# Experts and late weights in smaller transfers, and v as the stationary operand with the norm on turned heads

### What does this kernel compute?

```python
# x: (4, 512, 512)
def cell(h, x):                                   # scanned over 512 steps
    gi = x @ W_ih + b_ih; gh = h @ W_hh + b_hh
    r = sigmoid(i_r + h_r); z = sigmoid(i_z + h_z); n = tanh(i_n + r * h_n)
    return (1 - z) * n + z * h
# attention on the scanned states: 8 heads, two softmaxes each
attn = attn[:, :nh] - attn[:, nh:] * lmbda        # causal, softmaxed before
out = attn @ v                                    # 64 features a head
o = out in groups of 8 features
o = o * rsqrt(mean(o * o, -1) + EPS) * (1 - L_INIT)
x = x + o @ wo.T
# depthwise causal convolution over 4 steps, then per token:
y = sum over the 4 best of 32 experts of w_e * (rd @ Ud_e.T @ Cd_e.T) + shared expert
#   g = silu(rg @ Ug_e.T @ Cg_e.T); u = ru @ Uu_e.T @ Cu_e.T; rd = g * u @ Rd.T
x = x + y
```

### What was edited?

In the scan an expert is loaded in three pieces (each a factor with what it multiplies, in a new order in DRAM) and stored in three. The late weights (`stage`, `smalls`, `attn_w`), three transfers before the scan until now, become 31 pieces, two to every block of 32 steps.

In attention v is the stationary operand, so that the heads come out turned (features on partitions) and are no longer transposed. ScalarE copies four units at a time, unscaled. The softmax's row sums go into the norm instead: the mean squares come from a matmul with a group matrix, with the squared sums times EPS added by another; the reciprocal root is spread over the features by a third. VectorE multiplies it in, one column block at a time, and Wo runs with k outermost.

```diff
 for u in range(UE):
-    sp.dma_start(est[:, u, :], a["experts"][u]).then_inc(ex_ld[u], 16)
+    for n in range(3):
+        load_expert(u, n)
     sp.sem_inc(ex_st[u], 16)
-sp.dma_start(stage[:], a["stage"]).then_inc(small_loaded, 16)
-sp.dma_start(smalls[:], a["smalls"]).then_inc(small_loaded, 16)
-sp.dma_start(wT[:].rearrange("p k n -> p (k n)"), a["attn_w"]).then_inc(ws_ld, 16)
...
+def load_late(n):
+    if n < 3:
+        at = slice(n * STAGE // 3, (n + 1) * STAGE // 3)
+        sp.dma_start(stage[:, at], a["stage"][:, at]).then_inc(small_loaded, 16)
+    elif n < 7:
...
+    elif n < 31:
+        at = slice((n - 7) * WT_AT, (n - 6) * WT_AT)
+        sp.dma_start(wT_flat[:, at], a["attn_w"][:, at]).then_inc(ws_ld, 16)
+
+def pass_experts(it):
+    for q in range(NE * UE):
+        u, n = divmod(q, NE)
+        sp.wait_ge(ex_pc, it * (NE * UE) + (q + 3))
+        if n == 2:
+            load_late(it * UE + u)
         else:
...
+            piece, e = EX_PIECE[n], UE * it + u
+            sp.dma_start(comb_d[e][:, OUT_PIECE[piece]], ecomb[:, u, OUT_PIECE[piece]]).then_inc(ex_st[u], 16)
+            if e + UE < E:
+                load_expert(e + UE, piece)
...
 # TensorE, attention: weighing
-    if u >= 2:
-        pe.wait_ge(O_ok, b * NU + u - 1)
-    for hf in range(2):
-        for kb in range(i + 1):
-            last = mmul(K[6 + u % 2][:, hf * DH:(hf + 1) * DH], DT[:, u % 2, hf, kb * P:(kb + 1) * P],
-                        vv[:, kb, c * P + hf * DH:c * P + (hf + 1) * DH], start=kb == 0, stop=kb == i)
+    if c == 0 and i >= 2:
+        pe.wait_ge(O_ok, b * QT + i - 1)
+    for kb in range(i + 1):
+        for hf in range(2):
+            last = mmul(K[6 + i % 2][64 * hf:64 * hf + 64, c * P:(c + 1) * P], vv[:, kb, c * P + hf * DH:c * P + (hf + 1) * DH],
+                        DT[:, u % 2, hf, kb * P:(kb + 1) * P], start=kb == 0, stop=kb == i, tile_position=(0, 64 * hf))
...
 # TensorE, after the units
-for n in range(4):
+project(b + 1, 0)
+pe.wait_ge(s2_ok, (b + 1) * NU)
+pe.wait_ge(sq_p, (b + 1) * (QT - 1))
+pe.wait_ge(sq_d, b + 1)
+for i in range(QT):
+    mmul(K[4][:, (i % 2) * P:(i % 2 + 1) * P], sums2[:, i, :], eps_id, start=i == 0, stop=False)
+for par in range(2):
+    for c in range(KD):
+        last = mmul(K[4][32 * c:32 * c + 32, 0:2 * P], in_group[:, par, :], osq[:, c, par * 2 * P:(par + 1) * 2 * P],
+                    start=False, stop=par == 1, tile_position=(0, 32 * c))
+last.then_inc(ms_pe, 1)
+for n in range(1, 4):
...
-pe.wait_ge(on_ok, b + 1)
-for i in range(QT):
-    for k in range(KD):
-        last = tr(K[i][:, k * P:(k + 1) * P], osb[:, i, k * P:(k + 1) * P], ident[:])
-    last.then_inc(oT_pe, 1)
...
-for c in range(KD):
-    for k in range(KD):
-        last = mmul(K[4 + c][:], wT[:, k, 5 * D + c * P:5 * D + (c + 1) * P], oT[:, k, :], start=k == 0, stop=k == KD - 1)
-    last.then_inc(x2_pe, 1)
+pe.wait_ge(rn_ok, b + 1)
+for par in range(2):
+    for c in range(KD):
+        last = mmul(K[c][:, par * 2 * P:(par + 1) * 2 * P], of_group[32 * c:32 * c + 32, par, :],
+                    rsq[32 * c:32 * c + 32, :], start=True, stop=True, tile_position=(32 * c, 0))
+last.then_inc(rb_pe, 1)
+for k, c in WO:                                  # k outermost
+    if c == 0:
+        pe.wait_ge(oT_d, b * KD + OT_AT.index(k) + 1)
+    last = mmul(K[4 + c][:], wT[:, k, 5 * D + c * P:5 * D + (c + 1) * P], oT[:, k, :], start=k == OT_AT[0], stop=k == OT_AT[-1])
+    if k == OT_AT[-1]:
+        last.then_inc(x2_pe, 1)
...
 # ScalarE: heads of four units at once
+    act.wait_ge(PV_ok, b * NU + (i + 1) * 4)
+    cp(osT[:, :, i * P:(i + 1) * P], like(K[6 + i % 2][:], osT[:, :, i * P:(i + 1) * P])).then_inc(O_ok, 1)
...
 # VectorE: the norm
-lk(v.tensor_tensor(osq[:], osb[:], osb[:], ALU.mult))
-lk(v.tensor_reduce(msq[:], osq[:].rearrange("p i (n e) -> p i n e", e=8), AX.X, ALU.add))
-v.tensor_scalar(msq[:], msq[:], 1.0 / 8, EPS, ALU.mult, ALU.add).then_inc(ms_ok, 1)
+v.tensor_tensor(osq[:, :, last_tile], osT[:, :, last_tile], osT[:, :, last_tile], ALU.mult).then_inc(sq_d, 1)
...
-for i in range(QT):
-    last = v.scalar_tensor_tensor(osb[:, i, :].rearrange("p (n e) -> p n e", e=8), ...
...
+for n, c in enumerate(OT_AT):
+    dve.wait_ge(rb_pe, b + 1)
+    v.tensor_tensor(oT[:, c, :], osT[:, c, :], K[c][:], ALU.mult).then_inc(oT_d, 1)
```

More of the change, by code:

```diff
@@ L88, in build @@
         ones_row = keep(P)
+        eps_id = keep(P)
+        in_group = keep(2, 32)
+        of_group = keep(2, P)
         smalls = keep(SMALL)
@@ L130, in build @@
         assert cv.at <= top, (cv.at, top)
+        of_group4 = Carver(top)(4, 2 * P).rearrange("p j (n f) -> p j n f", n=2)
         st_sU = stage[:, 0:3 * RANK].rearrange("p (n m) -> p n m", m=RANK)
@@ L145, in build @@
         at_o = ca.at
-        osb = ca(QT, D)
+        osT = ca(KD, T)
         xrT = ca(KD, T)
@@ L150, in build @@
         stat = ca(4, 16)
-        msq = ca(QT, 64)
-        rsq = ca(QT, 64)
-        nwt = ca(QT, 64)
+        rsq = ca(QT * 64)
+        nwt = Carver(at_dm)(QT * 64)
+        osq = x2T[:, :, 3:3 + T]
+        sums2 = ca(QT, P)
         assert ca.at <= top, (ca.at, top)
-        osq = Carver(at_dt)(QT, D)
         shh = Carver(at_dm)(SFP // P, T)
@@ L229, in build @@
         pair = lambda n: [sem(f"{n}_{u}") for u in range(2)]
-        ex_ld, ex_st = pair("expert_loaded"), pair("expert_stored")
+        ex_ld = [[sem(f"expert_loaded_{u}_{n}") for n in range(3)] for u in range(2)]
+        ex_st = pair("expert_stored")
         ex_p, ex_pc = sem("expert_product"), sem("expert_copied")
@@ L251, in build @@
         x2_d = sem("x2_with_x")
-        ms_ok, rs_ok, on_ok = sem("mean_squares"), sem("rsqrt"), sem("normed")
-        oT_pe, oT_a, oT_d = sem("o_transposed"), sem("oT_act"), sem("oT_dve")
+        s2_ok, sq_p, sq_d = sem("row_sums_squared"), sem("squares_pool"), sem("squares_dve")
+        ms_pe, rs_ok, rn_ok = sem("mean_squares"), sem("square_root"), sem("norm_known")
+        rb_pe, oT_d = sem("norm_spread"), sem("oT_normed")
         x2_pe, y_ok = sem("wo_product"), sem("conv_done")
@@ L282, in build @@
         NPJ = 20
+        OT_AT = (0, 1, 2, 3)
+        WO = [(k, c) for k in OT_AT for c in range(KD)]
         BY_ACT = (0, 1, 2, 3, 4, 5, 9, 11, 13, 15, 17, 19)
@@ L299, in build @@
         EX_W = (FF, FF, D // 2, D // 2)
-        EX_U = (0, 1, 2, 2)
-        EX_C = (3 * RANK, 3 * RANK + FF, 3 * RANK + 2 * FF, 3 * RANK + 2 * FF + D // 2)
+        EX_PIECE = (0, 1, 2, 2)
+        EX_U = (0, RANK + FF, 2 * (RANK + FF), 2 * (RANK + FF))
+        EX_C = (RANK, 2 * RANK + FF, 3 * RANK + 2 * FF, 3 * RANK + 2 * FF + D // 2)
+        IN_PIECE = (slice(0, RANK + FF), slice(RANK + FF, 2 * (RANK + FF)), slice(2 * (RANK + FF), EIN))
+        OUT_PIECE = (slice(0, FFP), slice(FFP, 2 * FFP), slice(2 * FFP, EW))
+        STORED = 3 * 16
         EX_O = (0, FFP, 2 * FFP, 2 * FFP + D // 2)
@@ L320, in _, with load_expert @@
             sp.dma_start(lam[0:1, 0:32], a["lambdas"]).then_inc(lam_ld, 16)
-            one_of = lambda ap: ap.rearrange("o p m -> (o p) m")
-            ex_v = a["experts"].rearrange("(i u) p m -> u i p m", u=UE)
+            def load_expert(e, n):
+                sp.dma_start(est[:, e % UE, IN_PIECE[n]], a["experts"][e][:, IN_PIECE[n]]).then_inc(ex_ld[e % UE][n], 16)
             for u in range(UE):
-                sp.dma_start(est[:, u, :], a["experts"][u]).then_inc(ex_ld[u], 16)
+                for n in range(3):
+                    load_expert(u, n)
@@ L325, in _ @@
                 sp.sem_inc(ex_st[u], 16)
-            sp.dma_start(stage[:], a["stage"]).then_inc(small_loaded, 16)
-            sp.dma_start(smalls[:], a["smalls"]).then_inc(small_loaded, 16)
-            sp.dma_start(wT[:].rearrange("p k n -> p (k n)"), a["attn_w"]).then_inc(ws_ld, 16)
[L329 to L338, removed]
-                    else:
-                        sp.dma_start(one_of(cd_v[u, bass.ds(it, 1)]), ecomb[:, u, :]).then_inc(ex_st[u], 16)
-                        sp.dma_start(est[:, u, :], one_of(ex_v[u, bass.ds(it + 1, 1)])).then_inc(ex_ld[u], 16)
@@ L343, in _ @@
[L343 to L349, removed]
+            SM_AT, WT_AT = SMALL // 4, 6 * KD * D // 24
+            wT_flat = wT[:].rearrange("p k n -> p (k n)")
+            def load_late(n):
[3 more added lines that the diff above has]
+                elif n < 7:
+                    at = slice((n - 3) * SM_AT, (n - 2) * SM_AT)
+                    sp.dma_start(smalls[:, at], a["smalls"][:, at]).then_inc(small_loaded, 16)
+                elif n < 31:
+                    at = slice((n - 7) * WT_AT, (n - 6) * WT_AT)
+                    sp.dma_start(wT_flat[:, at], a["attn_w"][:, at]).then_inc(ws_ld, 16)
@@ L350, in _ @@
+            for it in range(NT):
+                if it < NT - 2:
+                    sp.wait_ge(gi_pe, (it + 1) * NC)
+                    load_x(a["x_blocks"][it + 2], it % 2)
+                pass_experts(it)
             for b in range(B):
@@ L364, in _ @@
```

(102 more changed lines are left out.)

### What does the profiler show before the change?

The page is one execution under the profiler, slowest core; times in us unless marked ns, Lnnn a source line. Parts: engine busy times, 40 slices in busy tenths (PEclk is TensorE's granted clock), DMA queues, the critical chain, the costliest instruction groups (busy, mean ns, idle before and its releaser), DMA issues.

```text
span 3151.2 us, 140799 instructions
## 1 busy us (share of the span) xinstructions
PE 2856.7 (91%) x61664; PEld 2152.5 (68%) x61664; DVE 1715.1 (54%) x7258; ACT 1124.7 (36%) x5068; POOL 595.2 (19%) x2298
## 2 busy tenths in 40 slices
PE   7999999999999999999999998998989987599990
PEld 6888887888888888887887645445445454477770
DVE  4666666666666666666666616336255264622226
ACT  3343343343333333333434325133142251144430
POOL 1222222222222222222222200000000000156650
PEclk9999999999999999999999998978989978799995
DMA  5101101010010101001010000000000000388878
GB/s 231 45 23 35 37 23 45 27 45 23 27 45 23 45 27 45 24 26 45 23 42 23 34 1 1 20 14 1 34 1 21 14 1 7 111 316 317 310 248 310
DMA packets 52569, 211.81 MB, mean 67 GB/s; under 512 B 7026, under 2 KB 9106, under 8 KB 49042
## 3 DMA queue, kind: packets, MB, share of 16 engines
q1 hardware_dynamic: 36242, 157.04, 13.9%
q0 software_dynamic: 13440, 41.98, 3.8%
q10 hardware_dynamic: 2304, 4.20, 0.3%
HBM read 146.56 MB, written 56.62 MB: 64 GB/s over the span
## 4 chain that ended last, share of the span: by engine, by line
PE 48%; DVE 27%; ACT 10%; issue 7%; DMA 4%; POOL 4%; POOLq 0%; SPq 0%; DVEq 0%; ACTq 0%
PE banks L506 17%; PE banks L593 9%; DVE arena L1001 4%; ACT arena L802 3%; PE banks L755 3%; POOL arena L424 3%; ACT arena L809 3%; DVE arena L1009 3%; DVE arena L1023 3%; PE banks L624 3%; DVE arena L1005 3%; DVE arena L1012 2%; DVE arena L1016 2%; DVE arena L1010 2%; PE banks L512 2%
## 5 line engine op out<-in xcount | busy, mean ns | idle before, releaser
L506 PE MATMUL banks<-arena 128*4 128x128 f32 x49152 | 1542.1, 273 | 60.2 <-issue 18.1
L506 PEld LDWEIGHTS banks<-arena 128*4 128x4 f32 x49152 | 1228.6, 87 | 343.1 <-DVE arena L1023 179.3
L1001 DVE STREAM_TRANSPOSE arena<-banks 128x128 f32<-128x128 f32 x512 | 163.5, 319 | 405.0 <-PE banks L506 405.0
L802 ACT ACTIVATE arena<-arena 128x16 f32<-128x16 f32 x512 | 116.3, 227 | 724.2 <-DVE arena L1005 724.2
L512 PE MATMUL banks<-arena 128*32 128x128 f32 (+2 forms) x7208 | 337.2, 296 | 18.2 <-issue 10.4
L785 ACT ACTIVATE arena<-banks 128x512 f32<-128x512 f32 (+5 forms) x457 | 194.4, 431 | 299.7 <-PE banks L637 83.1
L593 PE MATMUL banks<-arena 128*128 128x512 f32 x640 | 279.6, 595 | 1.4 <-POOL arena L426 1.4
L422 POOL TENSOR_TENSOR arena<-arena 128x8 f32<-128x8 f32 x512 | 108.2, 211 | 656.5 <-ACT arena L802 633.0
L512 PEld LDWEIGHTS banks<-arena 128*32 128x32 f32 x7208 | 214.5, 111 | 21.4 <-issue 19.8
L593 PEld LDWEIGHTS banks<-arena 128*128 128x128 f32 x640 | 121.7, 191 | 152.5 <-issue 152.5
L426 POOL COPY arena<-arena 128x16 f32<-128x16 f32 x512 | 109.7, 214 | 393.7 <-DVE arena L1023 393.7
(11 more groups left out here) (187 smaller groups left out, 3646.7 us busy)
## 6 DMA issues: line engine op xcount, KB each, us to landing
arena<-comb_d SPq DMA_DIRECT2D x96, 640.0 KB, 6.8
arena<-experts_dram SPq DMA_DIRECT2D x32, 800.0 KB, 6.3
comb_d<-arena SPq DMA_DIRECT2D x32, 640.0 KB, 3.8
arena<-y_d SPq DMA_DIRECT2D x16, 1024.0 KB, 8.7
arena<-attn_w_dram SPq DMA_DIRECT2D x1, 6144.0 KB, 33.3
arena<-x_blocks_dram SPq DMA_DIRECT2D x16, 256.0 KB, 6.5
arena<-x_columns_dram SPq DMA_DIRECT2D x4, 1024.0 KB, 5.9
shx_d<-arena POOLq DMA_DIRECT2D x4, 1024.0 KB, 4.7
```

The lines of the kernel that those rows point to most:

```text
L506: last = mmul(group(n, j), h[:, u % 2, k // 2, :, 1].rearrange("p (b q) -> p b q", q=2)[:, :, k % 2], grouped(whh[:, k, n * D:(n + 1) * D] ...
L802: av(sig1[:, :, 2], pre1, ACT.Sigmoid).then_inc(A_in, 1)
L1001: v.transpose(turned1[:].rearrange("p f b q -> p f q b"), in_chunks(K[0])).then_inc(turned_1, 1)
```

### How long did it take before?

| what | value |
|---|---|
| time, median of 3 | 3153.43 us (3152.78 to 3159.9) |
| profiled execution | 3153.05 us, span 3151.2 us |
| TensorE busy | 2856.7 us, 91% |
| VectorE, ScalarE, GpSimd busy | 54%, 36%, 19% |
| mean granted TensorE clock | 0.95 |
| scan | about 28 to 1809 us |
| attention, four batches | about 1809 to 2720 us |

### What did the forecast say?

It took TensorE's short matmuls and a chain through all engines to bound the scan, and TensorE also to limit attention's shorter units. 3153.4 - 18 (scan) - 22 (v) + 18 (Wo, norm) = 3131 us, between 3105 and 3158.

### Faster or slower?

Run time went down by 0.85%.

The changed kernel takes 3126.34 us (median of five, 3122.21 to 3134.67) against 3153.43 us; the ratio is 0.9915, with an interval of 0.9889 to 0.9942. The profiled execution spans 3120.5 us against 3151.2 us, 30.7 us less.

What follows compares the result with a forecast made beforehand.

Steps and rivals of the forecast that it cites:

- The scan, forecast as 18 us off: GRU scan: expert bursts a third as long should end before TensorE runs dry; 18 us off, start included.
- stalls behind bursts: GRU scan: TensorE stands still about 1.15 us behind two thirds of thirty 1,440 KB bursts, some 23 us.
- the start of the scan: Start of the scan: late weights no longer come all at once; perhaps some 4 of the 18 us.
- v as the stationary operand, forecast as 22 us off: Four attention batches: loading v instead of streaming it halves the weighing on TensorE; 22 us off in all.
- about 5.5 us a batch: Attention: gain from loaded v, from 5 us in the last three units and 2 among shorter ones, allowing for better clocks.
- Wo with k outermost and the longer norm, forecast as 18 us lost: Attention after Wo: convolution ends some 7.7 us later, half hidden; norm adds about 1 to 3 us; 18 us lost.
- 5 and 3 were forecast: Attention, late convolution and norm: 5 us lost in each of three batches and 3 in the last.

### Why the prediction held its time, and where two of its terms were off

The main cause: in the scan, TensorE no longer stands still behind the bursts in which the experts were moved. Its idle time with nothing to wait for fell from 43.5 us to 1.1 us, the scan ended 30.5 us earlier, and with the scan's part of the change alone the kernel took 3121.47 us, a ratio of 0.9915, the same as with the whole change. The attention part alone made it 0.27% slower (interval 0.09% to 0.45%), so on the whole attention gained nothing. The forecast was 3131 us, the measured time is 3126.34 us.

**The scan, forecast as 18 us off.** The mechanism was right and the size was not. The forecast put the stalls behind bursts at 23 us and took 18 us off, the start of the scan included. The profiles show 1.8 us up to the end of the first step, which is no clear gain (that end lay anywhere from 33.0 to 35.1 us in kernels whose first transfers were alike), 4.8 us over the next eight steps (32.1 to 27.3 us, where the 9 MB of late weights used to arrive) and 23.9 us from there on. So the 23 us was the right term for the bursts alone; the start came on top of it, and nearly nothing was left behind.

What about the bursts mattered was left open in the forecast, which spoke of their length alone. It is both that length and the length of a row. From the ninth step on the scan took 1739 us with whole transfers, 1735 us with thirds of long rows back to back, 1724 us with thirds of short rows back to back, 1720 us with long rows spread, and 1715 us with both. What ties a stall to a burst is the instruction queue. In the kernel before, from 70 to 1770 us, each of the 19 stalls of over a quarter of a microsecond ended 1.2 to 1.6 us after a packet of that queue had landed, and this packet had started 5.6 to 7.2 us after the one ahead of it, where the median of the scan is 3.8 us; only three other gaps were over 5.5 us. Behind nine of the 13 bursts without such a stall a packet started 0.4 to 2.6 us after the store was issued; behind none of the 19 with one did that happen. All 75 such stalls of five kernels ended 1.2 to 1.6 us after such a landing. In the changed kernel no gap was over 5.3 us, and TensorE had no such stall. That the engine lacked instructions is read from this tie; no run took the instructions' own transfers away, so it is argued, while the dependence on bursts and rows is shown.

The Trainium skill, "DMA: Bandwidth & Descriptors", section "Queues, rings and completion order", says that a DMA engine turns from one queue to the next only at the end of a packet, typically of 9 to 17 descriptors. The trace agrees that longer rows hurt more (36,242 packets of 4.3 KB in the data queue before, 58,706 of 2.7 KB after). What the profile counts as packets are single rows: a burst's 288 are 256 rows and 32 of 4 bytes, nine of a transfer for each of the 16 engines. By that rule a block of instructions would wait for one of these, an estimate of 0.24 us (249 of them took 16 engines 5 us at 75% busy), or, if the nine together are a packet, for nine, an estimate of 2.2 us. The blocks ahead of the 19 stalls came 1.8 to 3.4 us later than the median, so the trace agrees at most with the nine. With thirds of long rows back to back, where an engine has at most four of a transfer, an estimate of 1 us, blocks ahead of the 20 stalls still came up to 3.3 us late; that the rule alone does not explain. When a block was asked for the profile does not show.

**v as the stationary operand, forecast as 22 us off.** This step was borne out in part, and its size stays open between about 10 us and the forecast. The weighing did halve: a batch's 160 records on TensorE took 12.9 us at a granted clock of 0.89, where with v streamed they took 23.7 us at 0.88 (the third batch with only the scan changed, then of the changed kernel: window, length, busy PE, PEld, clock, DMA share, GB/s):

```profile
2264.21:2347.14 82.93, 23.72 (x160) 22.66 (x160) 0.88 0.00 1
```

```profile
2275.60:2355.68 80.08, 12.85 (x160) 9.02 (x160) 0.89 0.00 1
```

But the forecast counted about 5.5 us a batch of that time as open, worked out from one batch that ran at a clock of 0.74. At like clocks (0.86 to 0.88 with v streamed, 0.87 in the changed kernel) the 16 units take about 83.3 and 80.9 us: 2.4 us a batch, some 10 us in all. The rest of the time freed becomes waiting: in the third batch TensorE waited for VectorE's combination in 12 of the 16 units for 12.2 us before, and in 14 for 17.9 us in the changed kernel. The fall of 24.8 us between the two profiles, which seems to confirm the forecast, holds two batches of before at 0.74 that took 91.3 and 91.2 us; the same old attention code, run with only the scan changed, had 331.7 us of units instead of 350.3 us, in the fastest of its five executions.

Whole runs point higher. With the scan changed, the order of Wo's loops as before and the rest of attention new, the kernel took 3099.54 us, against 3121.47 us with the scan alone: 22 us less, the new norm included, while their profiles differ by 7.5 us. In six profiles with v stationary no batch of 24 ran below a clock of 0.78 or took over 84.0 us; with v streamed two of eight ran at 0.74. Whether the change keeps the clock from falling that far, or chance did, no run shows.

**Wo with k outermost and the longer norm, forecast as 18 us lost.** The mechanism was right, the size too small. With all four column blocks ending together, the convolution starts 11.5 us after Wo instead of 3.7 us, and the router comes 3.9 us later in three batches and 9.1 us in the last, where 5 and 3 were forecast with the norm included. What was not counted is that the router then runs partly at the low clock (1.2 GHz): 0.77 granted in the first batch after a wait of 4.7 us where it was 1.00 after 0.8 us, 9.6 to 11.0 us instead of 8.0, some 7 us over three batches. The new norm costs 1.4 us between projections, and saves 6.1 us in the last batch, where nothing hides it. With only the order of Wo's loops turned back, the kernel took 3099.54 us, 27 us less, at 0.9841 of the kernel before (interval 0.981 to 0.9871). That one line undoes what the rest of attention gains.

By these runs the scan gave about 27 us instead of 18, Wo's new order cost 23 to 27 us instead of 18, and the rest of attention gave 22 to 23 us, of which v's share is open. Two errors of nearly the same size, both too small, cancelled. That the total came close to the forecast is luck in that.

### What carries over to other kernels?

Look for short idle times with nothing to wait for, on an engine that runs many short instructions, and hold their times against the issue of large transfers: 1,440 KB every 55 us cost 24 us here, and neither shorter rows nor spread transfers alone gave it all back. When a matmul feeds a chain on another engine block by block, keep the block loop outermost, or the chain starts when it should be half done. Compare stages at like granted clocks before calling a difference a gain, and set whole runs beside them.

### What did the hardware show that was not expected?

The same attention code ran its 16 units at granted clocks from 0.74 to 0.90 in different batches and executions, and took 81.9 to 91.3 us for it. That spread of 9.4 us is more than the 2.4 us a batch that the change to v gives at like clocks. The stalls, too, differ with unchanged transfers: 43.5 us of "issue" before, 55.3 us with only attention changed.

The instruction queue moved 7.65 MB in 467 packets, 16.4 KB each. The Trainium skill, "Runtime: NRT & Kernel Launch", section "Terms", says that an engine's instruction memory is refilled in blocks of 16 KiB; the trace agrees.
